# Graph attention on eight cores: three batches of y turned by transposing transfers in place of TensorE

## What was changed

Batches 5, 6 and 7 are no longer turned on TensorE. ScalarE copies unit_y to f16 while it still lies row by row (y16_hi), at its steps 13, 17 and 21, and VectorE subtracts for the low half (y16_lo) at the same steps. SyncE then transposes each half, tile by tile, with four transfers of 128x128 f16 a half, eight a batch, from SBUF to SBUF into yt_hi and yt_lo. TensorE waits for a batch's eight transfers before the first scores of the batch. GpSimd's wait before it overwrites a buffer of unit_y goes by y16_lo for batch 7.

```diff
+XBAR_BATCH = 5
+XBAR_STEPS = {13: 5, 17: 6, 21: 7}
...
+        y16_hi = sb("y16_hi", [P, BATCHES - XBAR_BATCH, BATCH, D], f16)
+        y16_lo = sb("y16_lo", [P, BATCHES - XBAR_BATCH, BATCH, D], f16)
...
             for k in range(4, MT // ADJ_STEPS):
                 load_adj(k)
+            for i in range(BATCHES - XBAR_BATCH):
+                for half, done, turned_half in ((y16_hi, y16_hi_done, yt_hi), (y16_lo, y16_lo_done, yt_lo)):
+                    sp.wait_ge(done, i + 1)
+                    for j in range(BATCH):
+                        t = (XBAR_BATCH + i) * BATCH + j
+                        sp.dma_start(turned_half[:, t * P:(t + 1) * P], half[:, i, j, :],
+                                     transpose=True).then_inc(xbar_done[i], 16)
...
-                if b >= 2:
+                if b - 2 >= XBAR_BATCH:
+                    pool.wait_ge(y16_lo_done, b - 1 - XBAR_BATCH)
+                elif b >= 2:
                     pool.wait_ge(y_turned, b)
...
+            def y16_high(b):
+
+                act.wait_ge(y_unit_done, b + 1)
+                act.copy(y16_hi[:, b - XBAR_BATCH], unit_y[:, b % 2]).then_inc(y16_hi_done, 1)
...
-                if s % BATCH == 0 and s // BATCH + 1 < BATCHES:
+                if s % BATCH == 0 and s // BATCH + 1 < XBAR_BATCH:
                     y_hi(s // BATCH + 1)
+                if s in XBAR_STEPS:
+                    y16_high(XBAR_STEPS[s])
...
+            def y16_low(b):
+                dve.wait_ge(y16_hi_done, b - XBAR_BATCH + 1)
+                dve.tensor_tensor(y16_lo[:, b - XBAR_BATCH], unit_y[:, b % 2], y16_hi[:, b - XBAR_BATCH],
+                                  ALU.subtract).then_inc(y16_lo_done, 1)
...
-                if s % BATCH == 0 and b < BATCHES:
+                if s % BATCH == 0 and b < XBAR_BATCH:
                     y_lo(b)
+                if s in XBAR_STEPS:
+                    y16_low(XBAR_STEPS[s])
...
+                elif t % BATCH == 0 and t // BATCH < XBAR_BATCH:
+                    pe.wait_ge(y_split, t // BATCH + 2)
                 elif t % BATCH == 0:
-                    pe.wait_ge(y_split, t // BATCH + 2)
+                    pe.wait_ge(xbar_done[t // BATCH - XBAR_BATCH], 16 * 2 * BATCH)
...
-                if t % BATCH == 0 and 2 < b < BATCHES:
-                    if t == BOUND_STEP - 1:
-                        pe.wait_ge(ymax_done, 2)
+                if t % BATCH == 0 and 2 < b < XBAR_BATCH:
                     turn(b)
```

More of the change, by code:

```diff
@@ L153, in build @@
         y_rscale_done, out_scale_done = sem("y_rscale_done"), sem("out_scale_done")
+        y16_hi_done, y16_lo_done = sem("y16_hi_done"), sem("y16_lo_done")
+        xbar_done = [sem(f"xbar_done{b}") for b in range(XBAR_BATCH, BATCHES)]
         v_hi_done, v_ready = sem("v_hi_done"), sem("v_ready")
```

## The computation

```python
def _l2norm(v):
    n = jnp.sqrt(jnp.sum(v * v, axis=-1, keepdims=True))
    return v / jnp.maximum(n, EPS)
def _L0_gnn_ref(x, y, adj):
    cos = _l2norm(x) @ _l2norm(y).T
    masked = cos + (1.0 - adj) * NEG
    P = jax.nn.softmax(masked, axis=-1)
    return 0.5 * (P @ y) + 0.5 * x
h = jnp.maximum(_layernorm(x, axis=-1), 0.0)
x = x + _L0_gnn_ref(h, L0_gnn_y, adj)
```

## The kernel as it stood

| | |
|---|---|
| median of 3 runs | 72.98 us (72.7 to 73.31) |
| the profiled execution, its time | 73.06 us |
| the profiled execution, its span | 71.3 us (cores 69.6 to 71.3) |
| PE busy | 59.8 us (84%) |
| DVE busy | 58.7 us (82%) |
| ACT busy | 51.9 us (73%) |
| POOL busy | 47.3 us (66%) |
| PE in 39.5 to 65.4 us | 25.86 us of 25.9 |
| DVE in 34 to 39.5 us | 5.46 us of 5.5 |

### Its profile

How to read it: one execution, slowest core, us unless ns; L and a number is a source line. 1 busy time by engine, 2 the same in 40 slices (tenths; PEclk the granted TensorE clock), 3 DMA queues, 4 the chain that set the end, 5 groups by cost and what they waited for, 6 DMA issues and landing times.

```text
span 71.3 us, 1631 instructions; the slowest of 8 cores (69.6 to 71.3 us)
## 1 busy us (share of the span) xinstructions
PE 59.8 (84%) x559; PEld 40.6 (57%) x559; DVE 58.7 (82%) x140; ACT 51.9 (73%) x133; POOL 47.3 (66%) x63
## 2 busy tenths in 40 slices
PE   0079999995998699979994899999999999999800
PEld 0033544533674486658663577686777866799700
DVE  0075859989999999999999969599989999996550
ACT  5139479867799799995962699949799999972000
POOL 5803947488956099999997999999963999100000
PEclk9999999999999999999999999999999999999999
DMA  0979999899999999999820000000000000000022
GB/s 8 274 189 289 389 285 182 269 326 402 386 315 345 345 345 352 303 343 326 310 78 0 0 5 0 0 9 0 0 0 0 0 0 9 0 0 0 5 75 72
DMA packets 3464, 11.11 MB, mean 156 GB/s; under 512 B 384, under 2 KB 640, under 8 KB 3456
## 3 DMA queue, kind: packets, MB, share of 16 engines
q1 hardware_dynamic: 3456, 11.01, 47.7%
HBM read 10.75 MB, written 0.26 MB: 154 GB/s over the span
## 4 chain that ended last, share of the span: by engine, by line
PE 59%; DVE 24%; issue 7%; DMA 4%; ACT 1%; DVEq 1%
PE scores L599 7%; PE sums L632 7%; PE scores L652 7%; PE sums L633 7%; PE sums L630 7%; DVE w_lo L469 7%; PE scores L602 7%; PE scores L605 7%; DVE scores L462 5%; DVE v L432 5%; DMA x_sb<-x 4%; PE scores L609 3%; PE turned L641 3%; DVE squares_y L410 2%; DVE yt_lo L428 2%
## 5 line engine op out<-in xcount | busy, mean ns | idle before, releaser
L630 PE MATMUL sums<-v,w_hi 128*128 128x129 f16 x128 | 23.4, 220 | 0.8 <-DVE v L432 0.8
L632 PE MATMUL sums<-v,w_hi 128*128 128x128 f16 x128 | 23.4, 222 | 0.0
L633 PE MATMUL sums<-v,w_lo 128*128 128x129 f16 x128 | 23.4, 218 | 0.0
L351 ACT ACTIVATE w_hi<-scores 128x512 f16<-128x512 f32 x32 | 19.1, 597 | 4.5 <-DVE scores L462 4.3
L469 DVE SCALAR_TENSOR_TENSOR w_lo<-scores,w_hi 128x512 f16<-128x512 f32 x32 | 21.7, 680 | 0.5
L340 ACT ACTIVATE scores<-scores 128x512 f32<-128x512 f32 x32 | 19.0, 597 | 0.0
L599 PE MATMUL scores<-xt_hi,yt_hi 128*128 128x512 f16 x32 | 12.2, 380 | 2.8 <-DVE w_lo L469 2.6
L630 PEld LDWEIGHTS sums<-v,w_hi 128*128 128x128 f16 x128 | 12.4, 96 | 3.7 <-issue 1.2
L632 PEld LDWEIGHTS sums<-v,w_hi 128*128 128x128 f16 x128 | 12.4, 97 | 2.6
L633 PEld LDWEIGHTS sums<-v,w_lo 128*128 128x128 f16 x128 | 12.7, 99 | 0.0
L605 PE MATMUL scores<-xt_hi,yt_lo 128*128 128x512 f16 x32 | 12.1, 379 | 0.0
(11 more groups left out here) (80 smaller groups left out, 81.4 us busy)
## 6 DMA issues: line engine op xcount, KB each, us to landing
adj<-adj_t SPq DMA_DIRECT2D x16, 512.0 KB, 17.5
y_sb<-y SPq DMA_DIRECT2D x3, 512.0 KB, 11.0
y_sb<-y SPq DMA_DIRECT2D x2, 256.0 KB, 4.2
x_sb<-x SPq DMA_DIRECT2D x1, 256.0 KB, 3.1
out<-result SPq DMA_DIRECT2D x2, 128.0 KB, 2.0
```

The costliest lines, as they stand in the source:

```text
L351: act.activation(w_hi[:, t % W_SLOTS, :], weights_of(t), ACT.Copy, scale=PSCALE).then_inc(hi_ready, 1)
L630: pe.matmul(bank[:, o:o + ACC_W], hi, high, start=(t == 0 and j % PER_BANK == 0), stop=False, skip_group_check=True)
L632: pe.matmul(bank[:, o:o + D], hi, low, start=False, stop=False, skip_group_check=True)
L633: return pe.matmul(bank[:, o:o + ACC_W], lo, high, start=False, stop=(t == MT - 1), skip_group_check=True)
```

## Expected

It took VectorE to bound up to 39.5 us, then TensorE. Removed turns less the subtraction gained 0.6 us (72.4), but transfers landing at 63.6 us, 6.4 us late for batch 7, gave 79 us, range 72.2 to 87.

## Measured

New time over old: 1.180, so slower.

The changed kernel takes 85.95 us (85.47 to 86.61) against 73.03 us before: 1.180 times the time, 95% interval 1.175 to 1.184. In some executions the cores of one die show a lower clock and take longer; the ratio leaves such runs out, here the one of 85.47 us. The profiled execution took 86.61 us, with a span of 84.8 us on the slowest core against 71.3.

A forecast was written before the change was run, and what follows sets the result against it.

The forecast's parts named there:

- A transposing issue costs twice a plain one, 1.1 us: On SyncE's queue: each of 24 transposing transfers takes 1.1 us to issue, twice the plain issue; called the weakest term.
- The forecast's other end: On SyncE's queue: at 1.4 us for each transposing transfer, the kernel's end is near 87 us.
- the 84 us estimated from it: Time estimated for 24 DMA turns of 128x128 at the Trainium skill's 1309 ns each; no run showed it yet.
- the sum by rows: On SyncE's queue: 35.2 + 24 x 1.1 + 2.0 puts the last landing at 63.6 us, giving 79 us.
- Batch 7's lateness is the whole loss: At TensorE's start of batch 7: the last transfer lands 6.4 us after the wanted 57.2 us, with nothing else to do.
- Turns on TensorE lie on the path, 1.3 us: On TensorE from 39.5 us to the last scores: never idle, so three turns of 0.44 us leave the bounding work.
- The split of batch 5 costs VectorE 0.7 us ahead of the release: On VectorE at step 13: a new subtraction ahead of TensorE's release adds 0.7 us; ScalarE, idle then, copies free.
- 0.6 to 1.0 us elsewhere: On VectorE: range given for such subtractions away from the 1.79 us neighbour with SBUF operands; 0.7 was taken.
- The other side, all transfers landing in time at the plain price, 72.3 us: On SyncE's queue: transfers overlap, issue at the plain 0.5 us, all land in time; faster by over 1% had chance 0.23.

## Review

### Why the prediction was wrong

The forecast was 79 us, slower by some 6 us; the time became 85.95 us, slower by 12.9. The direction and the place were right, the size was not.

**The main cause.** TensorE waits for y's batches 5 to 7, and these wait for SyncE's queue, which takes 1.23 us to issue one transposing transfer, from 16x128 to 128x512, and issues 24 of them in a row: 31.3 us for 23 of them from 35.5 us on, while the DMA engines are busy 0.16 of the time. Batch 7 is there at 69.3 us, where TensorE wanted it at 57.2. With one transfer of 128x512 for every four of 128x128, thus 6 issues for the same bytes, the ratio to the kernel before falls from 1.180 to 1.032 and TensorE waits for no transfer.

**A transposing issue costs twice a plain one, 1.1 us.** This is the step that failed: the term that was mis-sized most. Twice the plain issue was near, 1.23 us measured and 0.60 for a plain copy of the same shape, but issues follow at 1.36 us on average, since three of 23 take 1.9 us and 0.04 us lies between two. 23 times 0.26 us is 6.0 us more than forecast. The start at 35.5 instead of 35.2 us and a landing after 2.4 instead of 2.0 us add 0.7. The forecast had counted one issue too many, 24 and then a landing that the rows count from the beginning of an issue, which takes 1.1 us off. So the last transfer lands at 69.25 and not at 63.6 us: 5.6 of the missing 7 us. The reason given for the price, the scattering of 2-byte elements, isn't borne out: the price hardly grows with their number, 1.23 us for 16x128 and 1.28 for 128x512. The forecast's other end, "near 87" us at 1.4 us an issue, is 86.0 by its own sum.

The Trainium skill (VectorE: DVE Perf Modes, The three transpose paths) puts a 128x128 turn by DMA at 1309 ns. The average of 1.36 us here lies 4% above it, and the 84 us estimated from it came closer than the sum by rows. That is partly luck: the issue counted too often, 1.3 us here, stood in for what the sum left out, such as the slower clock at the end, and the runs show the price to be that of an instruction and not of a 128x128 block. The Trainium skill (DMA: Bandwidth & Descriptors, Rules for kernel authors) advises to coalesce many small transfers, since under 64 KB mostly overhead is paid. The traces agree: 24 transfers of 32 KB cost 85.95 us, 6 of 128 KB 75.65.

**Batch 7's lateness is the whole loss.** Nearly: 12.19 of the span's 13.5 us. The rest, 1.3 us, was not in the sum. After the wait of 2.8 us for batch 7 TensorE ran at a granted clock of 0.55 for 3.6 us; cores whose clock stayed at 1.00 there took 13.8 us from batch 7 to the end, the slowest core 15.4.

**Turns on TensorE lie on the path, 1.3 us.** Right for the kernel before, by its rows, but not as a gain. With the transfers made cheap and the split of batch 5 out of the way the kernel gained 0.4% (72.82 against 73.08 us), 0.3 us and not 1.3. The forecast had that only TensorE counts in that stretch: with the turns gone it was busy 5.47 of 6.4 us from 50.8 to 57.2 us and idle for VectorE's low halves, where it had been busy 6.39.

**The split of batch 5 costs VectorE 0.7 us ahead of the release.** Too low. VectorE's subtraction for the low half stands ahead of the low half of tile 12's weights, which in the kernel before released TensorE near 39.5 us. It took 1.79 us there, and with the shorter operation behind it the path grew by 1.0 us. The prediction had named a neighbour of 1.79 us in the same place and took the cheaper figure; "0.6 to 1.0 us elsewhere" left out one of 1.41 us. It also left out the clock. With TensorE idle 2.1 to 2.3 us instead of 1.3, the granted clock fell to about 0.5 on some cores (the lower of two levels, 1.2 against 2.4 GHz), and products took 0.43 us instead of 0.22 for some 3 us. With the transfers made cheap, this split was the whole remaining loss: ratio 1.032 (75.65 us) with the split ahead of the release, 0.996 (72.82 us) with it one step later, behind the release. On cores whose clock didn't fall the longer wait left the span as it was before, so the loss is that of the clock. In the changed kernel itself the split doesn't show on the chain of waits, since the queue is issuing from 35.5 us without a pause. ScalarE wasn't idle at its copy for this split, at 34.9 us, as the forecast had it, but the copy cost nothing there: ScalarE waited 2.4 us for VectorE soon after.

**The other side, all transfers landing in time at the plain price, 72.3 us.** From the rows of the changed kernel it would have taken an estimated 0.84 us from one issue to the next, 23 of them and a landing of 2.4 us between 35.5 and 57.2 us. Plain copies of the same shape do issue at 0.6 us and land in time, but even they took 75.05 us in the profiled run, and not 72.3. That run's two slowest cores are those whose clock fell behind the split; plain copies with the split moved were not run.

### What to carry to other kernels

Before work moves to a DMA queue, count instructions times the price of an issue on that queue and hold it against the time per batch: the DMA engines can be nearly idle while the queue is the bottleneck, and stores behind it wait as well (24 transposing transfers whose result nobody used made the time about 2% longer that way: the stores went out at 70.3 us instead of 67.9). Make each transposing transfer as large as the layout allows; up to 128x512 the price stayed nearly the same here. Where one engine releases another, put new work behind the release, not ahead of it, and expect that an engine just behind the bounding one takes up most of what is freed, as VectorE did here with 0.9 of 1.3 us.

### What the runs showed of the hardware

- A transposing transfer of f16 costs SyncE's queue 1.23 us at 16x128, 32x128, 64x128 and 128x128, 1.25 at 128x256 and 1.28 at 128x512; a plain copy of 128x128 0.60. In the changed kernel the median was 1.20 on some cores. Some took 1.9 us and more; what sets those apart wasn't tried.
- It lands 2.4 us after its issue begins, a plain copy of 128x128 after 1.8 to 1.9.
- Idling of 2.2 to 2.3 us in TensorE was followed by a granted clock of 0.53 on one core and of 1.00 on another of the same execution; in the kernel before, with 1.3 us, it stayed near 1.00 on all cores. In the changed kernel a wait of 3.3 us on core 1 was followed by 1.00, one of 2.8 us on the slowest core by 0.55: what else decides it stays open.
